# Residual, norm, routing, experts and store of a two-layer model as one pipelined stage, and the scan's B spread in bfloat16 parts

### What does this kernel compute?

```python
xr = x1 @ w_in; u = silu(conv4(xr[..., :256]) + conv_b)          # x1: attention + residual
x_dbl = u @ w_xproj                                               # 256 -> 8 + 16 (B) + 16 (C)
delta = softplus(x_dbl[..., :8] @ w_dt + b_dt); A = -exp(A_log)
h = exp(d_t * A) * h + (d_t * u_t) * b_t                          # 256 steps, 256 channels x 16 states
y = sum_n h * c_t; y = ((y + u * Dp) * silu(res)) @ w_out + x1
x = x + ga * y
h = layernorm(x) * (1 + cb) + sb
probs = softmax(h @ router_w)                                     # 16 experts
weights, idx = top_k(probs, 2); weights /= weights.sum() + 1e-9
comb = sum(one_hot(idx) * weights)
out = (silu(h @ wg_s) * (h @ wu_s)) @ wd_s                        # shared: 128 inner
out += ((silu(h @ wg_r) * (h @ wu_r)) * comb) @ wd_r              # routed: 16 x 32 inner
x = x + gb * out
```

### Which lines change?

In the scan stage B is split into three bfloat16 parts whose sum is B (ScalarE and GpSimd, rows 32, 64 and 96 of one tile), and a bfloat16 matmul with a selecting matrix spreads it. The front of a unit begins one slot earlier and is dealt out anew: convolution in two slots, then the gate projection, then two slots for what comes after. Weights and vectors of the experts are loaded during the scan. The four stages behind it become one: 8 chunks of 512 tokens, in each five blocks of 128 inner rows (four of routed experts, one shared). A block is held transposed, inner rows on partitions, so that the hidden values need no transposes; the experts' weights per token are turned, again in three bfloat16 parts, and spread to the inner rows by a matmul. The gate is multiplied into the down weights, routing is done for 4 or 8 tiles at a time by comparisons, and each chunk is stored as it is done.

```diff
@@ mamba_stage
+    FRONT = PAIRS + 3            # was PAIRS + 2
-        sp.dma_start(kept[p], xd[DR:DR + 2 * DS, p, :])
+        if u == 3:
+            ahead.load(sp)
+        sp.dma_start(kept[p], xd[C_ROW:C_ROW + DS, p, :])
 # GpSimd
-    if part == 6: steps(v)
+    if part == 6: split_b(v)     # left = xd[B rows] - split[B rows]
+    if part == 7: split_low(v)   # split[96:112] = left - mid
+    if part == 8: steps(v)
 # TensorE, spread_b
-    matmul(Bps[:, j * T:(j + 1) * T], sel[:, n:n + 1].to_broadcast([DR + 2 * DS, P]), xd[:, u % 2, :])
+    matmul(Bps[:, j * T:(j + 1) * T], sel[:, n:n + 1].to_broadcast([P, P]), split[:, u % 2, :])   # BF16
 # TensorE, front
-    0: turn   1: convolve, gate_in   3: narrow   4: widen       output at slot 3
+    0: turn   1: convolve block 0   2: convolve block 1   3: gate_in   5: narrow   6: widen   output at slot 2
 # ScalarE
-    0: copy_x   2: silus   3: copy_small   4: bend   5: soften
+    0: copy_x   4: silus   5: copy_small   6: bend, split_mid   7: soften
+  copy_small: activation(split[rows, v % 2, :], F1[rows, 0:T], Copy)          # first part
+  split_mid:  activation(mid, left, Copy); activation(split[64:80, v % 2, :], mid, Copy)
@@ build
-            mamba_stage(k, y)
+            ahead = MoeAhead(k, first, z)
+            mamba_stage(k, y, ahead)
             clear_released_semaphores(nc)
-            gate_row = k.sb(first, "gate_row3", [P, B, P])
-            gate_stage(k, 3, gate_row)
-            between_stage(k, 2, y, z)
-            moe_stage(k, z, gate_row)
-        store_stage(k)
+            moe_stage(k, y, ahead)
@@ moe_stage: CH = 8 chunks, CT = 4 tiles, W = 512, BLOCKS = 40, GROUPS = [(0,), (1,), (2, 3), (4, 5), (6, 7)]
+    # tensor
+    for s in SLOTS:              # range(-10, 45)
+        if is_block(s): up(s)
+        if s in TURN: turn(TURN[s])
+        if s in ROUTER: router(ROUTER[s])
+        if s in SPREAD: turn_parts(SPREAD[s])
+        if is_block(s - 1): spread(s - 1)
+        if is_block(s - 3): down(s - 3)
+  def up(n):
+      pe.wait_ge(hT_ready, c + 1)
+      pe.wait_ge(silued, max(n - 1, 0))
+      nc.tensor.matmul(G[n % 2], Wg, x, start=True, stop=True).then_inc(g_done, 1)
+      pe.wait_ge(multiplied, max(n - 1, 0))
+      nc.tensor.matmul(U[n % 2], Wu, x, start=True, stop=True).then_inc(u_done, 1)
+  def spread(n):               # not for the shared block
+      pe.wait_ge(combT_ready, group_of[c] + 1)
+      pe.wait_ge(weighted, routed_block(n))
+      nc.tensor.matmul(C, sel[:, j, :], combT[:, c * CT:(c + 1) * CT, :], start=True, stop=True).then_inc(c_done, 1)
+  def down(n):
+      pe.wait_ge(weighted, routed_block(n) + 1)     # shared block: multiplied, n + 1
+      for t in range(CT):
+          last = nc.tensor.matmul(Y[:, t * P:(t + 1) * P], hidT[:, n % 4, t * P:(t + 1) * P],
+                                  Wdg[:, (2 * c + t // TT) % 4, j, :], ...)
+    # vector, in the order of a slot
+    shift(SHIFT[s]); multiply(s); weight(s - 1); add_experts((s - 8) // HB); residual(STATS[s])
+    lower(ROUTER[s]); probabilities(FIRST[s]); runners_up(SECOND[s]); split(THIRD[s])
+  def multiply(n):             # silued, u_done
+      nc.vector.tensor_tensor(dst, U[n % 2], sg[:, n % 3, :], ALU.mult).then_inc(multiplied, 1)
+  def weight(n):               # multiplied, c_done, downed
+      nc.vector.tensor_tensor(hidT[:, n % 4, :], C, prod[:, n % 2, :], ALU.mult).then_inc(weighted, 1)
+    # scalar, in the order of a slot: 512-wide silu of G, then
+    root (table, Ln, Exp); copy_turned; normalise (4 x Identity); raise_logits (table, Exp); copy_parts
+    # gpsimd: gate(c): y *= gate2; modulate(c): y *= scale, y += shift; gate_down(c): Wdg = Wd * gate3
+    # sync, per chunk
+    sp.wait_ge(x_added, c + 1)
+    sp.dma_start(out[:, c * CT:(c + 1) * CT, :], k.x[:, c * CT:(c + 1) * CT, :]).then_inc(stored, 16)
```

More of the change, by code:

```diff
@@ L1908, with mamba_stage @@
 PAIRS = DS // 2
-FRONT = PAIRS + 2
-def mamba_stage(k, h):
+FRONT = PAIRS + 3
+B_ROW, C_ROW, SMALL = 32, 64, 80
+def mamba_stage(k, h, ahead):
     nc, d = k.nc, k.dram
@@ L1931, in mamba_stage @@
         sres = sb("sres", [P, 3, NB, T])
-        xd = sb("xd", [DR + 2 * DS, 2, T])
+        xd = sb("xd", [SMALL, 2, T])
+        split = sb("split", [P, 2, T], BF16)
+        left, mid = sb("left", [B_ROW + DS, T]), sb("mid", [B_ROW + DS, T], BF16)
         pos = sb("pos", [P, NB, T])
@@ L1960, in at_slot, with fronts_at @@
             return (s // PAIRS, s % PAIRS) if 0 <= s < B * PAIRS else (-1, 0)
-        def front_at(s):
-            v, part = (s + FRONT) // PAIRS, (s + FRONT) % PAIRS
-            return (v if v < B else -1), part
+        def fronts_at(s):
+            first = (s + FRONT) // PAIRS
+            return [(v, s + FRONT - PAIRS * v) for v in (first - 1, first) if 0 <= v < B]
         def wait_place(engine, event, s, ring):
@@ L1992, in _ @@
         def _(pool):
-            for e in (delta_ready, du_ready, weighted):
+            for e in (delta_ready, du_ready, weighted, left_ready, split_ready):
                 e.start(pool)
+            nc.gpsimd.memset(split[:, :, :], 0.0).then_inc(inited, 1)
             nc.gpsimd.memset(xT[:, :, 0:DC - 1], 0.0).then_inc(inited, 1)
@@ L2017, in _ @@
             for s in SLOTS:
-                v, part = front_at(s)
                 weight(s - 1)
-                if part == 6 and v >= 0:
-                    steps(v)
+                for v, part in fronts_at(s):
+                    if part in (6, 7):
+                        wait_place(pool, weighted, s, 1)
+                    if part == 6:
+                        split_b(v)
+                    if part == 7:
+                        split_low(v)
+                    if part == 8:
+                        steps(v)
         @block.tensor
@@ L2034, in turn, with convolve @@
                 last.then_inc(turned.sem, 1)
[L2036 to L2043, removed]
+            def convolve(v, b):
+                if b == 0:
+                    pe.wait_ge(x_ready.sem, x_ready.at(v, 1))
+                    pe.wait_ge(dt_taken.sem, dt_taken.at(v - 1, 1))
+                for tap in range(DC):
+                    last = nc.tensor.matmul(F1[:, b * T:(b + 1) * T], Wc[:, tap, b * P:(b + 1) * P],
+                                            xT[:, v % 2, tap:tap + T], start=(tap == 0), stop=(tap == DC - 1))
+                if b == NB - 1:
+                    last.then_inc(conved.sem, 1)
             def gate_in(v):
@@ new lines, in moe_stage @@
+def moe_stage(k, y, ahead):
+    nc, d = k.nc, k.dram
+    CH, CT = NT // 4, 4
+    W = CT * P
+    GROUPS = [(0,), (1,), (2, 3), (4, 5), (6, 7)]
+    STATS = {-10: 0, -8: 1, 0: 2, 1: 3, 10: 4, 11: 5, 20: 6, 21: 7}
+    ROOT = {-9: 0, -7: 1, 2: 2, 12: 3, 22: 4}
+    SHIFT = {-9: 0, -7: 1, 3: 2, 13: 3, 23: 4}
+    NORMAL = {-8: 0, -6: 1, 3: 2, 4: 3, 13: 4, 14: 5, 23: 6, 24: 7}
+    TURN = {-7: 0, 1: 1, 5: 2, 6: 3, 15: 4, 16: 5, 25: 6, 26: 7}
+    ROUTER = {-6: 0, 2: 1, 7: 2, 17: 3, 27: 4}
+    FIRST = {-5: 0, 3: 1, 8: 2, 18: 3, 28: 4}
+    SECOND = {-4: 0, 3: 1, 9: 2, 18: 3, 28: 4}
+    THIRD = {-3: 0, 4: 1, 9: 2, 19: 3, 29: 4}
+    SPREAD = {-2: 0, 5: 1, 10: 2, 20: 3, 30: 4}
+    BLOCKS = CH * HB
+    SLOTS = range(-10, BLOCKS + 5)
+    group_of = {c: g for g, chunks in enumerate(GROUPS) for c in chunks}
+    STEPS = 25
@@ L2291, in moe_stage @@
[L2291 to L2298, removed]
@@ L2299, in moe_stage @@
-        chain = ev("chain", 2 * TT)
-        block = ctx.enter_context(nc.Block())
+        rows = ahead.rows + [sb("rows", [P, B // 2, 3, P])]
+        order, sel32, sel = sb("order", [P, NE]), sb("sel32", [PARTS * NE, 4, P]), sb("sel", [PARTS * NE, 4, P], BF16)
+        identh = sb("identh", [P, P], BF16)
+        stats, moments = sb("stats", [P, NT, 6]), sb("moments", [P, NT, 2])
+        rstd, minus, eps = sb("rstd", [P, NT]), sb("minus", [P, NT]), sb("eps", [P, 1])
+        hT = sb("hT", [P, NT, P])
@@ new lines, in moe_stage @@
+        prob, mark, one1, one2, comb, left = (sb(n, [P, NT, NE]) for n in "prob mark one1 one2 comb left".split())
+        most, total, p1, p2, first, second, wsum, w1, w2 = (
+            sb(n, [P, NT]) for n in "most total p1 p2 first second wsum w1 w2".split())
+        parts = sb("parts", [P, NT, PARTS, NE], BF16)
+        combT = sb("combT", [PARTS * NE, NT, P], BF16)
+        sg, prod, hidT = sb("sg", [P, 3, W]), sb("prod", [P, 2, W]), sb("hidT", [P, 4, W])
+        Wdg = sb("Wdg", [P, 4, HB, P])
@@ new lines, in moe_stage @@
+        psum = k.ps(ctx, "me_psum", [P, 7, 512])
+        G, U = (psum[:, 0], psum[:, 1]), (psum[:, 2], psum[:, 3])
+        C, Y, F = (psum[:, i] for i in range(4, 7))
+        turned_parts = k.ps(ctx, "me_turned_parts", [P, 1024], BF16)
+        (loaded, rows_in, inited, gated, added, counted, averaged, logged, inverted, shifted, normal, scaled, modulated,
+         turned, hT_ready, routed, lowered, exped, step, split_ready, parts_turned, combT_ready, g_done, u_done, silued,
```

(224 more changed lines are left out.)

364 lines of the change are left out of this document (182 added, 182 removed).

### Where does the old version spend its time?

How to read it: one execution, slowest core, us unless ns; L and a number is a source line. 1 busy time by engine, 2 the same in 40 slices (tenths; PEclk the granted TensorE clock), 3 DMA queues, 4 the chain that set the end, 5 groups by cost and what they waited for, 6 DMA issues and landing times. The chain is left out here.

```text
span 5031.5 us, 167186 instructions
## 1 busy us (share of the span) xinstructions
PE 4556.1 (91%) x73156; PEld 2966.4 (59%) x73156; DVE 3206.1 (64%) x4495; ACT 2803.1 (56%) x4080; POOL 2573.5 (51%) x1408
## 2 busy tenths in 40 slices
PE   7499999999999999999999999999679998999465
PEld 5266666666666666666666666666445544555244
DVE  3476766767666767667666767677333326888554
ACT  4256665656665656666565656666433435666355
POOL 0266666666666666666666666666221114666400
PEclk8699999999999999999999999999879978999799
DMA  1100001000110010000100011000100002111100
GB/s 53 49 13 18 20 16 37 24 17 20 30 27 20 17 30 24 23 20 17 38 21 18 20 28 32 18 17 19 37 12 5 5 0 76 69 68 69 46 8 21
DMA packets 192843, 138.23 MB, mean 27 GB/s; under 512 B 122572, under 2 KB 178901, under 8 KB 190053
## 3 DMA queue, kind: packets, MB, share of 16 engines
q1 hardware_dynamic: 192101, 127.32, 8.5%
HBM read 68.37 MB, written 4.29 MB: 14 GB/s over the span
## 5 line engine op out<-in xcount | busy, mean ns | idle before, releaser
L1017 POOL TENSOR_TENSOR tf_qk<-tf_qk,tf_rot 128x1024 f32<-128x1024 f32 x384 | 908.7, 2366 | 1217.7 <-DVE tf_rot L1400 1217.7
L1083 PE MATMUL tf_psum<-tf_Wqkv,tf_xsT 128*128 128x512 f32 x1536 | 749.6, 611 | 68.2 <-issue 44.5
L1024 POOL TENSOR_TENSOR tf_qk<-tf_qk,tf_rn 128x1024 f32<-128x1024 f32 x384 | 724.3, 1913 | 54.3 <-ACT tf_rn L1283 54.2
L1276 ACT ACTIVATE tf_sq<-tf_psum 128x1024 f32<-128x1024 f32 x384 | 393.3, 1024 | 533.8 <-DVE tf_rot L1400 533.8
L1396 DVE TENSOR_TENSOR tf_qk<-tf_psum,tf_table 128x1024 f32<-128x1024 f32 x384 | 467.5, 1218 | 265.9 <-PE tf_psum L1083 264.8
L1156 PE MATMUL tf_psum<-tf_probT,tf_V 32*64 32x64 f32 (+1 forms) x27648 | 493.8, 219 | 8.6 <-issue 8.1
L1083 PEld LDWEIGHTS tf_psum<-tf_Wqkv,tf_xsT 128*128 128x128 f32 x1536 | 274.5, 194 | 352.4 <-issue 341.6
L1406 DVE TENSOR_REDUCE tf_ss<-tf_sq 128x16 f32<-128x1024 f32 x384 | 457.6, 1192 | 21.6 <-ACT tf_sq L1276 21.6
L1156 PEld LDWEIGHTS tf_psum<-tf_probT,tf_V 32*64 32x64 f32 x27648 | 442.8, 133 | 47.5 <-issue 42.6
L1400 DVE TENSOR_TENSOR tf_rot<-tf_psum,tf_table 128x1024 f32<-128x1024 f32 x384 | 465.9, 1213 | 0.0
L1065 PE MATMUL tf_psum<-ident,tf_qk 128*128 128x128 f32 x3072 | 408.9, 276 | 3.4 <-ACT tf_qT L1295 2.4
(11 more groups left out here) (288 smaller groups left out, 7907.2 us busy)
## 6 DMA issues: line engine op xcount, KB each, us to landing
mb_Csb<-mb_kept SPq DMA_DIRECT2D x16, 2048.0 KB, 7.0
tf_zr<-z SPq DMA_DIRECT2D x96, 128.0 KB, 2.7
z<-tf_z SPq DMA_DIRECT2D x48, 256.0 KB, 2.5
tf_Wqkv<-in_Wqkv_split SPq DMA_DIRECT2D x18, 512.0 KB, 3.7
tf_zu<-z SPq DMA_DIRECT2D x97, 64.0 KB
tf_zu<-z SPq DMA_DIRECT2D x97, 63.5 KB
tf_zsh<-tf_z SPq DMA_DIRECT2D x96, 64.0 KB
tf_zsh<-tf_z SPq DMA_DIRECT2D x96, 63.5 KB
```

The lines of the kernel that those rows point to most:

```text
L1017: nc.gpsimd.tensor_tensor(v, v, rot[:, kind, :], ALU.add).then_inc(added.sem, 1)
L1024: nc.gpsimd.tensor_tensor(v, v, rn[:, t, HEADS * kind:HEADS * (kind + 1)].unsqueeze(2) .to_broadcast([P, HEADS, HD]), ALU.mult).then_inc(n ...
L1083: last = nc.tensor.matmul(proj[:, half, :], xsT[:, step.unit(0), WIN + t * P:WIN + (t + 1) * P], Wqkv[:, c:c + 512], start=True, stop=True)
L1276: nc.scalar.activation(sq[:, kind, :], flat2(proj), ACT.Square).then_inc(squared.sem, 1)
```

### How fast was the old version?

| | us |
|---|---|
| median of 3 runs | 5036.1 (5034.69 to 5037.89) |
| profiled execution, and its span | 5033.68, 5031.5 |
| TensorE, VectorE, ScalarE, GpSimd busy | 4556.1, 3206.1, 2803.1, 2573.5 |
| scan stage, from one unit to the next | 32.1 |
| last operation of the scan stage ends | 4699.6 |
| residual and norm | 4711.0 to 4748.0 |
| experts | 4748.0 to 5021.9 |
| store, to the end | 5022.1 to 5031.5 |

### What was predicted before the run?

TensorE was taken to bound the scan before, VectorE after, and TensorE's work the 40 blocks behind it. 5036 minus 56 (scan) minus 147 (behind it) gave 4833 us; predicted 4832 us, range 4785 to 4885.

### Faster or slower?

Faster: a run takes 3.4% less time than it did.

The changed kernel takes 4863.6 us (median of 4 runs, 4857.6 to 4874.6); its ratio to the kernel before is 0.9661, with an interval of 0.9647 to 0.9675.

| us | before | after | difference |
|---|---|---|---|
| ahead of the scan stage (not touched) | 4155.1 | 4149.1 | -6.0 |
| scan stage | 544.5 | 508.0 | -36.5 |
| all behind it | 331.9 | 204.3 | -127.6 |
| span | 5031.5 | 4861.4 | -170.1 |

The account below looks back on a forecast made before the run.

Parts of the forecast that it names:

- 56 us in the scan: Scan stage: each unit falls from 32.1 to 28.6 us, 3.5 us a unit, 56 us over 16 units.
- 147 behind it: Behind the scan: the 332 us of the old stages become 185 us in the new stage, 147 less.
- TensorE bounds a unit at 32.1 us: Scan before the change: TensorE is busy without a break and sets the unit's length of 32.1 us.
- the pace afterwards: Scan after: VectorE sets the pace at 27.6 us a unit, TensorE nearly as full at 26.2; 28.6 taken.
- waiting for TensorE once a unit: Scan before: VectorE waits 3.07 us ahead of the put-in after a convolution; other slots follow each other in 3.32 us.
- 0.74 us a slot: B spread in the scan: float32 matmuls 1.13 us, bfloat16 0.39, so about 0.74 us a slot or 5.9 a unit.
- set-up and first chain: Ahead of the blocks: 6 us of set-up and some 25 us for a first chain of norm, routing and transposes.
- 40 blocks: Expert blocks of the new stage: 3.4 us each on TensorE, 136 us in all.
- turns and routers on TensorE: New stage, counted behind the blocks: 10 us of turns that don't hide.
- drain and last store: End of the new stage: 8 us of drain and last store.
- The three parts named for a block: TensorE per block: two up projections 1.98 us, the spread about 0.4, four down matmuls 1.1; given as 3.4 us.
- The strongest way to a slower kernel: Nearly every block waits through its routing chain, over 8.5 us, and the split stalls the scan: about 5060 us; slower 0.03.

### Why the prediction held, and where its sizes failed

The forecast was 4832 us in a range of 4785 to 4885; 4863.6 was measured. The gain was forecast as 56 us in the scan and 147 behind it; the trace has 36.5 and 127.6, each some 20 us less, and 6 us in the part ahead, which was not touched. The mechanism held in both places, and the range was wide enough for two errors of the same sign.

**The main cause.** Three quarters of the gain lie behind the scan: four stages that took 331.9 us became one of 204.3. 100 of the 128 us come from the experts, where TensorE's idle time fell from 102 to 29 us and its busy time from 172 to 145. The old loop stopped TensorE in every tile or pair of tiles: 53.4 us for the products of the tile ahead, 28.2 for copies of turned hidden values, 10.4 for the gate. With blocks held transposed there is nothing to turn or copy, the gate sits in the weights, and blocks overlap. When each block was run to its end before the next, the kernel took 4916.0 us, and what is behind the scan 245.1 us instead of 204.3, 41 more. When the routing was left out of the old loop, the kernel's time didn't change (ratio 0.9995), but that run only moved the loads of ScalarE's function tables about, 1.28 us each: the wait for the products was about 2.05 us in units with no load ahead of silu, 4.95 with two, and 3.3 to 3.5 in the old loop, with one. By these waits an estimated 20 of the 53.4 us hung on the table load and the rest on the chain of products itself. So the traces show what held the old loop, and a run shows the worth of overlap; what the missing transposes gave by themselves, no run settles. The remaining 28 us are the ends: VectorE begins 1.9 us after the scan where it began 11.4 after, only the first chunk's norm and routing stand ahead of the experts, and the store runs chunk by chunk, so that 3.4 us follow the last matmul where 9.5 followed the experts.

**The scan.** That TensorE bounds a unit at 32.1 us was right. TensorE was busy for all 32.10 us of a unit before. With the float32 spread put back in the new kernel a unit takes 31.06 us and TensorE is busy for 30.07 of it; with the bfloat16 spread 29.74 and 25.21. Of the scan's 36.5 us, 21.5 hang on that spread; what gave the other 15.0, the new order of the front or the wider tile that the spread reads, stays open. The step that failed is the pace afterwards: VectorE was to go almost unhindered, at 28.6 us, since it was read as waiting for TensorE once a unit, for 3.07 us. The trace before has three waits in a unit, of 3.07, 0.46 and 0.61 us, and after the change about as many are left: 13.0 us in 200, or 1.9 a unit, because the spread queues behind an adding of states that waits for GpSimd. With the spread moved ahead of that adding the wait vanished, and a wait of 1.6 us a unit for the gating took its place; the unit came to 29.16 us. I had counted TensorE's work and VectorE's, but not the order of the queue that joins them to GpSimd. The Trainium skill, "FP8 and Floating Point Precision", section "TensorE Precision Notes", has true float32 as four passes through the array. The trace agrees where the float32 spread was put back into the new kernel: from the start of the two matmuls of a slot to the start of the next matmul it is 0.86 us, and 0.22 with bfloat16. The forecast's 0.74 us a slot was the difference of whole records, 1.13 and 0.39 us, which run on while the next matmul has begun; between starts it is 1.06 to 0.22, or 0.84.

**The stage behind.** The terms against their measures:

| term | forecast | measured |
|---|---|---|
| set-up and first chain | 31 | 26.8 |
| 40 blocks | 136 (3.4 each) | 125 (3.12 each, in a steady stretch) |
| turns and routers on TensorE | 10 | 13.5 |
| TensorE waiting among the blocks | 0 | 29.4 |
| rest of the blocks' 174.2 us, among it blocks at half clock | 0 | 6.3 |
| drain and last store | 8 | 3.4 |

The sum was 185 and came to 204.3. (The three parts named for a block, 1.98, 0.4 and 1.1 us, add to 3.48 and not 3.4, 3 us more in 40 blocks.) The missing term is the waits: 15.4 us for the addition of a finished chunk to `x`, 13.6 for routing weights. Terms that came out shorter (first chain, blocks and drain, 20 us together) hid part of it, which is luck. The waits are linked: with the addition put ahead of the products on VectorE the first vanished, that for routing grew by 6.8, one for GpSimd by 3.2, and the stage gained only 5.8 us. Part of the waits for routing is VectorE's pace: operations that ran beside GpSimd took several times longer (last section), which lengthens the two first chains by an estimated 4.4 and 6.8 us, and TensorE waits 11.0 and 9.5 us for these chains. The strongest way to a slower kernel, that nearly every block waits through its routing, was far off: routing is waited for five times, 24.6 us in all. Its price of 5060 us doesn't follow from the terms: blocks of 8.5 us make 389 us behind the scan, so 5037 us with the forecast gain in the scan and 5093 without any.

The clock has a part in the rest. The granted clock is 0.51 from 4660 to 4690 us, the lower level of 1.2 GHz, after TensorE had stood mostly idle through the first chain; the first up matmul there takes twice as long as later ones:

```profile
4683.85 2.08 PE L2470 MATMUL me_psum<-me_hT,z 128*128 128x512 f32 x2
...
4694.10 1.13 PE L2470 MATMUL me_psum<-me_hT,z 128*128 128x512 f32 x2
...
4740.37 1.02 PE L2470 MATMUL me_psum<-me_hT,z 128*128 128x512 f32 x2
```

### What carries over to other kernels?

When small stages run one tile at a time, count the waits that return with every tile: here a transposed, overlapped layout took away 92 us of them and brought 29 us of others among the blocks, against 27 us less of TensorE's work. After relieving the bounding engine, follow the queue order of the engine that was relieved; its next wait, not the next engine's busy time, sets the new pace. A wait removed in such a pipeline is worth its size only if no other stands behind it: of 15.4 us removed, 5.8 were gained, and of 1.9 us a unit, 0.6.

### What did the hardware show that I had not expected?

VectorE's small operations on two SBUF inputs grew several times longer while GpSimd worked. Timeline of the first routing chain after, VectorE and GpSimd:

```profile
4674.91 0.93 DVE L2613 TENSOR_TENSOR me_mark<-me_prob,me_p 128x64 f32<-128x64 f32 x1
...
4676.94 3.02 POOL L2420 TENSOR_TENSOR me_Wdg<-z,ah_rows 128x640 f32<-128x640 f32 x2
4677.09 0.22 DVE L2617 TENSOR_REDUCE me_first<-me_mark 128x4 f32<-128x64 f32 x1
4677.35 1.20 DVE L2619 TENSOR_TENSOR me_one<-me_order,me_first 128x64 f32<-128x64 f32 x1
4678.58 1.46 DVE L2624 SCALAR_TENSOR_TENSOR me_prob<-me_one,me_prob 128x64 f32<-128x64 f32 x1
...
4680.33 0.22 DVE L2629 TENSOR_TENSOR me_mark<-me_prob,me_p 128x64 f32<-128x64 f32 x1
```

GpSimd runs to about 4680.0. Until then the operations with two inputs take 0.69 to 1.46 us, about the 1.26 to 1.5 us of one GpSimd operation; behind it the same shapes take 0.22; a reduction, with one input, takes 0.22 in both. Over 0.22 each, the first two routing chains lose 4.4 and 6.8 us this way (five and seven operations). The Trainium skill has a rule that fits, in "SBUF — State Buffer", section "SBUF: two separate sides": VectorE and GpSimd share a pair of ports as "an exclusive lock, not a bandwidth split", which an operation of VectorE with two SBUF inputs needs against a GpSimd operation that reads SBUF. The trace agrees, as far as an overlap in time can show it; no run took GpSimd's work out of the routing, so the 11.2 us are an estimate.
